# Block numbers of four items in one register load, taken apart by shift and mask on VectorE's sequencer

**Trace summary.** The page is one execution under the profiler, slowest core; times in us unless marked ns, Lnnn a source line. Parts: engine busy times, 40 slices in busy tenths (PEclk is TensorE's granted clock), DMA queues, the critical chain, the costliest instruction groups (busy, mean ns, idle before and its releaser), DMA issues. The chain is left out here.

```text
span 5220.0 us, 148839 instructions
## 1 busy us (share of the span) xinstructions
PE 3472.8 (67%) x31371; PEld 3132.9 (60%) x31372; DVE 2891.7 (55%) x14684; ACT 2671.6 (51%) x6767; POOL 3200.7 (61%) x3302
## 2 busy tenths in 40 slices
PE   4667667676666666776666666666666665666665
PEld 4666666665666666666555565555555555666665
DVE  6777677766666666675444444444444443444445
ACT  3666666665555555564444344333333334555555
POOL 3777777777777777577777777777777770000000
PEclk7776777766666767698887778778778877778877
DMA  4222222222222222256656656555565654555554
GB/s 114 54 54 54 54 54 55 54 55 55 55 55 55 55 55 55 65 140 140 139 139 139 135 139 136 132 132 133 132 133 133 133 128 130 138 141 139 140 140 122
DMA packets 766526, 535.90 MB, mean 103 GB/s; under 512 B 553853, under 2 KB 567108, under 8 KB 766144
## 3 DMA queue, kind: packets, MB, share of 16 engines
q1 hardware_dynamic: 661376, 316.99, 30.3%
q0 software_dynamic: 104896, 216.58, 14.5%
HBM read 419.96 MB, written 115.07 MB: 102 GB/s over the span
## 5 line engine op out<-in xcount | busy, mean ns | idle before, releaser
L740 POOL DMA_INDIRECT records<-rec,to x1639 | 1624.3, 991 | 516.7 <-issue 459.1
L469 POOL DMA_INDIRECT rows<-node_table,meta x1639 | 1567.2, 956 | 517.2 <-issue 468.0
L836 PE MATMUL ps_g<-wm,feat 128*128 128x128 f32 x3624 | 1009.2, 369 | 0.0
L763 ACT ACTIVATE apart<-dsts,nid 128x512 bf16<-128x512 int32 x453 | 326.9, 722 | 1133.3 <-DMA feat<-feat_h 1132.8
L552 PE MATMUL ps_o<-rows,wgt 128*128 128x130 f32 x3624 | 772.8, 378 | 85.5 <-DVE wgt L643 79.3
L999 PE MATMUL ps_a<-rec,hot 128*128 128x128 f32 x3624 | 574.9, 336 | 304.6 <-DVE hot L1024 304.6
L999 PEld LDWEIGHTS ps_a<-rec,hot 128*128 128x128 f32 x3624 | 560.6, 249 | 318.9 <-DVE hot L1024 161.4
L867 DVE TENSOR_SCALAR rel<-meta,b 128x4 f32<-128x4 int32 x453 | 120.8, 267 | 1123.3 <-DMA feat<-feat_h 1123.1
L835 PE MATMUL ps_g<-first,hot_t 128*128 x5436 | 741.8, 255 | 0.0
L552 PEld LDWEIGHTS ps_o<-rows,wgt 128*128 128x128 f32 x3624 | 662.1, 273 | 105.5 <-DVE wgt L643 99.1
L836 PEld LDWEIGHTS ps_g<-wm,feat 128*128 128x128 f32 x3624 | 724.9, 248 | 0.0
(11 more groups left out here) (195 smaller groups left out, 5839.9 us busy)
## 6 DMA issues: line engine op xcount, KB each, us to landing
rec<-records SPq DMA_DIRECT2D x453, 258.0 KB, 2.8
dsts<-dst_h SPq DMA_DIRECT2D x453, 256.0 KB
feat<-feat_h SPq DMA_DIRECT2D x453, 128.0 KB
rows<-node_table,meta POOLq DMA_INDIRECT x1639
records<-rec,to POOLq DMA_INDIRECT x1639
meta<-meta_h SPq DMA_DIRECT2D x907, 4.0 KB
node_table<-second SPq DMA_DIRECT2D x1, 3275.0 KB, 20.9
xt_sb<-xt SPq DMA_DIRECT2D x1, 3200.0 KB, 12.5
```

The lines of the kernel that those rows point to most:

```text
L469: pool.indirect_dma_start(out=rows[:, s, j, :], out_offset=None, in_=g.table_d, in_offset=bass.IndirectOffsetOnAxis(ap=meta[:, s, j, 0:1], ...
L740: pool.indirect_dma_start(out=g.rec_d, out_offset=bass.IndirectOffsetOnAxis(ap=to[:, s, j:j + 1], axis=0), in_=rec[:, s, j, :], in_offset= ...
L763: nc.scalar.activation(apart[:, :], dsts[:, c % SLOTS, :], ACT.Abs, bias=g.nid[:, bass.ds(k, 1)], scale=-1.0).then_inc(s_apart, 1)
L836: mm = nc.tensor.matmul(to_j, feat[:, s, j * P:(j + 1) * P], g.wm2[:, :], start=False, stop=True)
```

**Starting point.**

| what | value |
|---|---|
| median of three runs | 5219.35 us (5218.57 to 5224.21) |
| profiled execution, its own time | 5222.01 us |
| span of its profile | 5220.0 us |
| busy over the span | PE 67%, PEld 60%, DVE 55%, ACT 51%, POOL 61% |
| sum stage: first record load issued / first instruction of the next stage | 4325.27 us / 5187.03 us |
| 4330 to 4724 us: busy PE, DVE, ACT | 262.16, 187.21, 221.36 us of 394 |
| the same stretch: granted clock, DMA share, GB/s | 0.80, 0.51, 141 |

**Task.**

```python
# layer 1: attention over the edges
h = x @ W.T
e = leaky_relu(h @ a_left.T [src] + h @ a_right.T [dst])
alpha = softmax of e over the edges of each dst
x = layernorm(x + segment_sum(h[src] * alpha, dst))
# layer 2: sum of messages over the edges of each src
msg = concatenate([x[dst], edge_attr_32, edge_attr_32_n2], axis=1)
agg = segment_sum(msg, src)
x = layernorm(x + 0.5 * (agg @ Wm + bm) + (x @ Wr + br))
```

**Change tried.** In the setup stage VectorE makes one more table, `packed`, in which the entry of item k holds the block numbers of items k to k+3 as digits of six bits. In the sum stage VectorE's sequencer loads one entry of `packed` for four items, where it loaded six entries of `bt` ahead for six items, and works out each item's block number from that register by a shift and a mask.

```diff
+DIGIT = 6
+PACK = 4
+PACKED_ONES = sum(1 << DIGIT * n for n in range(PACK))
...
                 link(nc.vector.tensor_scalar(g.bt[:, a, :], g.b128[0:1, a, :], 1.0 / P, None, ALU.mult))
+                if a == SRC:
+                    link(nc.vector.tensor_scalar(has[:, :], g.b128[0:1, a, :], 1.0 / P, None, ALU.mult))
+                    for n in range(1, PACK):
+                        link(nc.vector.scalar_tensor_tensor(has[:, 0:KC - n], g.b128[0:1, a, n:KC], float(1 << DIGIT * n) / P, has[:, 0:KC - n],
+                                                            ALU.mult, ALU.add))
+                    link(nc.vector.tensor_copy(g.packed[:, :], has[:, :]))
...
         def _(dve):
-            named = {}
+            held = {}
+
+            def block_of(i, c):
+
+                if c == 0 or (c - 1) % PACK == 0:
+                    held[0] = dve.value_load(g.packed[0:1, bass.ds(i * SLOTS + c, 1)], min_val=0, max_val=NB * PACKED_ONES)
+                nth = (c - 1) % PACK if c else 0
+                digit = (held[0] >> (DIGIT * nth)) & ((1 << DIGIT) - 1)
+                return bass.ds(nc.s_assert_within(digit, 0, NB, skip_runtime_bounds_check_because="each digit is a block's number, at most NB"), 1)
...
-                if isinstance(k, int) and k == 2 or c >= DEPTH and c % SLOTS == DEPTH:
-                    for ahead_by in range(1 if c < DEPTH else SLOTS):
-                        if item(i, c + ahead_by - 2):
-                            named[id(i), c + ahead_by] = dve.value_load(g.bt[0:1, SRC, bass.ds(k + ahead_by - 2, 1)], min_val=0, max_val=NB)
-                b = bass.ds(named.pop((id(i), c)), 1) if item(i, c - 2) else None
+                b = block_of(i, c - 2) if item(i, c - 2) else None
...
         g.filled = sb("filled", [1, KC], i32)
+        g.packed = sb("packed", [1, KC], i32)
```

**Estimate beforehand.** After the change SyncE's record-load issue was to bound the sum stage, 1.24 us an item, 1.29 us with losses. 453 x (1.90 - 1.29) = 276 us saved, less about 4 us setup: 5219 - 272 = 4947 us, range 4910 to 5015.

**Outcome.** The kernel now needs 5.1% less time.

The kernel after takes 4952.36 us (median of four runs, 4950.06 to 4955.4) against 5219.69 us before; the ratio is 0.9487, with a 95% interval of 0.947 to 0.9503. That is 267 us less. The two profiled spans differ by 270.3 us (5220.0 and 4949.7).

What follows compares the result with a forecast made beforehand.

Steps and rivals of the forecast that it cites:

- the stall of 4.11 us: Sum stage, VectorE: stands still 4.11 us before a hot tile once in six items, its sequencer making six register loads.
- its sum: Whole sum stage: 453 x (1.90 - 1.29) = 276 us saved, less about 4 us of setup, giving 4947 us.
- TensorE's low clock: Sum stage, TensorE: clock 0.59 follows the 4 us stalls; these go, so the clock is expected mostly high.
- TensorE's own pace: Sum stage: 8 matmul records an item take TensorE 0.89 us at full clock, 1.33 us at clock 0.59.
- SyncE, at 1.24 us an item: Sum stage after the change: SyncE issues one record load every 1.24 us, though slots are free, and sets the pace.
- losses: Sum stage after the change: small losses raise SyncE's pace from 1.24 us to 1.29 us an item.
- A lone load: Sum stage, VectorE: 0.44 us at the stage's start; three per twelve items at some 0.45 us, 0.11 us an item.
- Shift and mask: Sum stage, VectorE: one of each added per item, allowed 0.1 to 0.2 us, entered as 0.15 us an item.
- the 1.1 us of the prediction: Sum stage after the change: VectorE needs 0.85 + 0.11 + 0.15 = about 1.1 us an item.
- The setup: Setup stage: six small serial instructions added, costing about 4 us.
- strongest rival: Sum stage: digits reworked per operand behind a wait, 1.0 us an item or more; about 5265 us; slower had chance 0.03.
- milder rival: Sum stage: TensorE stays at the low clock, 1.4 us an item, 5000 us; no chance of its own given.

**Why the prediction was right, and which of its steps were not.**

**The main cause.** The change acts in the sum stage, in which VectorE, ScalarE and TensorE add up 453 items of 512 records each. The gain of 267 us (5219.69 to 4952.36 us) comes from the end of a stall: VectorE's sequencer made six register loads in a row, and VectorE did nothing for 4.11 us in every six items. With the stalls went the low clock at which TensorE worked behind each of them. The lines of these loads in the kernel before (ns min/median/max):

```profile
L1019 DVEq FUSED_REGOPS  x749: 57/183/190, 4330.9 to 5185.4; - x188
L1019 DVEq TENSOR_LOAD <-bt x453: 297/301/329, 4330.6 to 5185.1; - x151
L1019 DVEq SEQ_ASSERT  x453: 23/23/33, 4331.1 to 5185.7; - x151
```

What shows the cause is a kernel with as many loads as before, but one per item and without any packing: 4994.99 us, 225 us of the gain. Needing a quarter of the loads is worth only the remaining 43 us. That the change packs four numbers in one register matters less than that it stopped bunching the loads.

**The limit before.** The prediction read the stall of 4.11 us as the six loads, and held SyncE, which issues the loads of the records from DRAM, to have slack. Both hold: with SyncE's own register load taken out of the kernel before (its loop counter then gives the first edge, so other records are read, as many bytes), the time stayed at 5219.94 us (ratio 0.9995, 0.9985 to 1.0005). The stage of 861.7 us makes 11.4 us per six items, where the prediction wrote 11.3; its sum used 1.90 us an item, which is right.

**The clock.** The prediction said that TensorE's low clock follows the stalls and would go with them. The granted clock of the sum stage was 0.80 before and is 1.00 after, a mean of the levels of 1.2 and 2.4 GHz before and the upper one alone after. One idle time of TensorE in the kernel before, 4.11 us long, ended at 4701.75 us, and TensorE then worked for 7.25 us on end:

```profile
4701.75 7.25 PE L999 MATMUL ps_a<-rec,hot 128*128 128x128 f32 x48 [4.11 <-DVE hot L1024]
```

From 4703 to 4706 us its granted clock was 0.59, and from 4706 to 4709 us 1.00. By the Trainium skill, "TensorE: Matmul & The Clock Gate", section "What's actually happening", the throttled clock is the default and activity releases it. The trace agrees: the clock was low behind the idle time and full once TensorE had worked on.

What the low clock cost was shown by a kernel in which the loads are still bunched, but TensorE is kept busy through the stall by matmuls that nobody reads. It took 5116.95 us at a granted clock of 1.00 in the stage. That is 2.2% or 112 us less than the kernel before, and its sum stage was 113 us shorter (749 against 862 us). VectorE's add waited for TensorE for 105.4 us in the stage before and for 1.5 us there. So of the 225 us that spreading gives, about half are the lower clock behind each stall, as far as the parts add up. The prediction had this effect in it only as a condition for TensorE's own pace, and put no price on it in the time before. The rest of the 225 us can be in part the share of a load that hides behind the instruction ahead of it, worked out from idle times and not shown by a run of its own: six bunched loads left VectorE idle for 4.11 us, six lone ones for 6 x 0.48 to 0.59 = 2.9 to 3.5 us, that is 0.6 to 1.2 us in six items or 43 to 93 us in 453. No run separated what is left over.

**The limit after.** The prediction named SyncE, at 1.24 us an item, and with losses 1.29 us. Measured were 1.28 us between issues, no wait of SyncE at all, and 585 us / 453 = 1.29 us an item. With SyncE's register load taken out of the kernel after, the time fell to 4870.05 us and the stage to 1.11 us an item. SyncE's own work fell by that to about 0.6 us an item, so the register load, its address and its check of bounds are some 0.7 us of the 1.28 us; the DMA instruction itself is 0.33 us. The mechanism was right, but the 0.05 us of losses stood on no row, and that they fit so closely is luck: most distances between issues are the 1.23 to 1.25 us forecast, 7 of 46 are 1.38 or 1.64 us, and 6.8 us lie between the last issue and the end of the stage.

The Trainium skill, "Perfetto Trace Analysis", section "What "DMA-bound" means", tells a limit at the issuing sequencer by a track that is solid DMA slices. Here such slices fill 0.33 of 1.28 us, a quarter, and the sequencer was the limit all the same; the measurement decides.

**A lone load was mis-sized.** The prediction took 0.44 us from the one lone load of the trace before, at the start of the stage, where the loop has not begun. In the loop of the kernel after a lone load shows as 0.59 to 0.60 us of idle time. The term is 0.15 us an item in place of 0.11 us.

**Shift and mask were mis-sized the other way.** The prediction allowed 0.15 us an item. A kernel in which the loaded register is used as it is, without shift and mask, took 4948.90 us (4947.84 to 4950.69), within what can be told from 4952.36 us. On VectorE they show as some 0.07 us at most items: where nothing is waited for and no load is due, the one-hot (`hot`) tiles of the kernel after come mostly 0.91 to 0.95 us apart, those of the kernels without shift and mask mostly 0.85 to 0.90 us. What VectorE needs can be read where SyncE's register load was taken out: from 4400 to 4800 us load-free tiles that wait for nothing come 0.89 us apart on average there (258 of them at 0.85 to 0.95 us), and tiles with a load 1.56 us (56 of them). That gives (3 x 0.89 + 1.56) / 4 = 1.06 us an item, an estimate, against the 1.1 us of the prediction; with 0.85 us for the base and 0.15 us for the load, 0.06 us are left for shift and mask. The two errors nearly cancel, and neither reached the time, since SyncE's 1.28 us lies above both.

**The setup.** The prediction added 4 us for six instructions. They are five: one scaling, three multiply-adds and one copy, and VectorE has 14689 instructions in the trace after against 14684 before. By them the first instruction of the next stage comes 3.3 us later (87.25 against 83.97 us). The sum stage itself started 6.6 us later; among three kernels with the setup of before, its start lay between 4324.3 and 4334.4 us, so the other 3.3 us are within what differs from run to run.

**The other side.** The prediction's strongest rival was that shift and mask are worked out anew for each operand, behind a wait, at 1 us an item; the kernel would then have been slower. They are worked out once per item: one item in four needs the mask alone and three need both, 1.75 operations an item, and the trace after has 791 for 453 items, of 40 to 51 ns each:

```profile
L1042 DVEq ALU_OP  x791: 40/45/51, 4337.8 to 4916.0; - x198
L1042 DVEq FUSED_REGOPS  x453: 57/57/64, 4337.9 to 4916.1; - x151
```

The second line stood in the kernel before as well. The milder rival, TensorE at the low clock and 5000 us, is answered by the granted clock of 1.00.

**What to carry to other kernels.**

An idle time ahead of an instruction that is put down to "issue" and repeats every few tiles can be a sequencer at work, as it was here: look for register loads, and spread them, one behind each instruction that covers part of it, before making them fewer. Before pricing the gain, look for the engine that is next: the one whose sequencer issues at a fixed distance while its slots are free. And count what a regular stall does to TensorE's clock: here the low clock behind each stall was worth about 112 of the 225 us that spreading the loads gave back, though the stall was on another engine.

**What the runs showed of the hardware.**

- A register load from SBUF by VectorE's sequencer is a TENSOR_LOAD of 0.30 us with register operations and a bounds check about it; six in a row took 4.11 us of idle time beyond the rel instruction, and one alone in the loop 0.48 to 0.60 us.
- A shift and a mask on a register of VectorE's sequencer are 40 to 51 ns each. They moved most load-free hot tiles from 0.85 to 0.90 us to 0.91 to 0.95 us apart.
- Work that nobody uses made the kernel before 2.2% faster: eight matmul records of 128x512 in f32 ahead of every sixth item raised the granted clock from 0.80 to 1.00, with VectorE's stall unchanged.
- Without SyncE's register load the stage ran at 1.11 us an item, with ScalarE busy for 375 of 400 us (1.04 us an item), VectorE in need of about 1.06 us an item and the DMA at 240 GB/s. Which of them is the next limit was not tried.
